# Scan layer of a two-layer metaformer: silus parted around the copy of B, output projection at steps 8 and 9, raw blocks of the next chunk begun at step 14

## What was changed

Output projection: both halves now come at step 8 on TensorE, the second after the first half's sum; the residual sums (`to_result`) move on VectorE into the scans of steps 8 and 9, between the second and the third block (before: after step 8 and after step 13). The store moves from step 13 to 12. Silus: the one of xc stays after the decays of step 4's turn, that of the gate moves behind the copy of B of step 5's. Softplus terms: log and back of blocks 1 and 2 move ahead of the copy of B at steps 9 and 10. Normalization (`variances`, `normalize`), transposes and `to_u` come a step earlier. Raw blocks: block 0 of the next chunk is projected at step 14 and read at step 15, block 1 projected at step 15 and read at step 0, and the rest follow up to step 3 instead of step 4.

```diff
                         spread_out(n + 1, i - 9)
-                    if i == 13 and not first:
+                    if i == 12 and not first:
                         store(n - 1)
...
-            def scan(n, i, prepare):
+            def scan(n, i, finish, prepare):
                 u = n * N + i
...
                     if j == DVE_J:
+                        if i in (8, 9) and finish:
+                            to_result(n - 1, i - 8)
                         if i in (10, 11, 12) and prepare:
...
                         to_gated(n - 1)
-                    scan(n, i, not last)
+                    scan(n, i, not first, not last)
                     if i == 8 and not (isinstance(n, int) and n + 2 >= COUNT):
                         statistics(n + 2)
-                    if i == 8 and not first:
-                        to_result(n - 1, 0)
-                    if i == 13 and not first:
-                        to_result(n - 1, 1)
-
             over_chunks(dve, body, 2)
...
-            def silus(m):
+            def silu_of_xc(m):
                 act.wait_ge(raw_read, (m + 1) * 2 * JB)
...
                 s_.activation(xc[:], raw[:, 0, :, :], ACT.Silu).then_inc(xc_ready, 1)
+
+            def silu_of_gate(m):
                 s_.activation(slot(gate, m, 2).rearrange("p s j t -> p (s j) t"), raw[:, 1, :, :], ACT.Silu
...
                 to_raw(0, k)
-            silus(0)
+            silu_of_xc(0)
+            silu_of_gate(0)
             to_dbc(0)
...
             copy_b(0, 1)
+            to_raw(1, 0)
...
                         if i == 0:
-                            to_raw(n + 1, 0)
-                        if i == 2:
+                            to_raw(n + 1, 1)
+                        if i == 1:
                             to_raw(n + 1, 3)
-                        if i == 4:
+                        if i == 3:
                             to_raw(n + 1, 5)
...
                         if i == 9:
-                            to_back(n + 1, BLOCK_0, 1)
-                    if i == 15 and more:
+                            to_log(n + 1, BLOCKS_1_2, 2)
+                        if i == 10:
+                            to_back(n + 1, BLOCKS_1_2, 2)
+                    if i == 14 and more:
                         to_u(n + 2, 1)
...
                         copy_b(n + 1, i + 2 - N)
+                    if i == 5 and not last:
+                        silu_of_gate(n + 1)
                     if i in (10, 11, 12) and not last:
...
                         if i == 0:
-                            to_raw(n + 1, 1)
-                        if i == 1:
                             to_raw(n + 1, 2)
-                        if i == 3:
+                        if i == 2:
                             to_raw(n + 1, 4)
                         if i == 4:
-                            silus(n + 1)
+                            silu_of_xc(n + 1)
                         if i == 6:
...
                         if i == 9:
-                            to_log(n + 1, BLOCKS_1_2, 2)
-                        if i == 10:
-                            to_back(n + 1, BLOCKS_1_2, 2)
+                            to_back(n + 1, BLOCK_0, 1)
                     if i == 10 and more:
                         guess_root(n + 2)
-                    if i == 12 and more:
+                    if i == 11 and more:
                         normalize(n + 2)
-                    if i == 14 and more:
+                    if i == 13 and more:
                         to_u(n + 2, 0)
+                    if i == 15 and more:
+                        to_raw(n + 2, 0)
...
                         inflow_of(n + 1, i + 2 - N)
-                    if i == 9 and more:
+                    if i == 8 and more:
                         variances(n + 2)
...
                     pe.wait_ge(normed_ready, m + 1)
-                    if not (isinstance(m, int) and m <= 2):
-                        pe.wait_ge(result_ready, m * 2 - 2)
                     wait_past(pe, delta_ready, m * JB)
...
             project_in(1, 0)
+            project_in(1, 1)
...
                 for i in range(N):
-                    if not last:
-                        if i == 0:
-                            project_in(n + 1, 1)
-                            project_in(n + 1, 2)
-                        if i == 1:
-                            project_in(n + 1, 3)
+                    if not last and i == 0:
+                        project_in(n + 1, 2)
+                        project_in(n + 1, 3)
                     if i == 1 and not first:
...
                     if not last:
+                        if i == 1:
+                            project_in(n + 1, 4)
                         if i == 2:
-                            project_in(n + 1, 4)
-                        if i == 4:
                             project_in(n + 1, 5)
...
                     if i == 8 and not first:
-                        if last:
-                            pe.wait_ge(result_ready, n * 2)
-                        else:
+                        if not last:
                             pe.wait_ge(v_read, (n + 2) * JB)
                         project_out(n - 1, 0)
+                        pe.wait_ge(result_ready, n * 2 + 1)
+                        project_out(n - 1, 1)
                     if i in (9, 10, 11) and not last:
                         if i == 9 and not first:
-                            pe.wait_ge(result_ready, n * 2 + 1)
+                            pe.wait_ge(result_ready, n * 2 + 2)
                         sum_delta(n + 1, i - 9)
...
                         accumulate(n, (i - 3) // 2)
-                    if i == 12 and not first:
-                        if last:
-                            pe.wait_ge(result_ready, n * 2 + 1)
-                        else:
-                            pe.wait_ge(delta_ready, (n + 2) * JB)
-                            pe.wait_ge(dx_ready, (n + 2) * JB)
-                        project_out(n - 1, 1)
-                    if i == 14 and more:
+                    if i == 13 and more:
                         transpose(n + 2, 0)
                         transpose(n + 2, 1)
+                    if i == 14 and more:
+                        project_in(n + 2, 0)
                     if i == 15:
...
                         if more:
-                            project_in(n + 2, 0)
+                            project_in(n + 2, 1)
```

## What the kernel has to compute

```python
# x: (16, 64, 64, 96) -> u: (16, 4096, 96) after a layer norm; d_inner 192, d_state 16, dt_rank 6
xz = einsum('blc,ec->ble', u, W_in);  xs, z = split(xz, 2)
xp = pad(xs, 2 tokens in front)
xc = silu(sum(xp[:, k:k + L, :] * conv_w[:, k] for k in range(3)) + conv_b)
dbc = einsum('bld,ed->ble', xc, W_x)           # dt, Bm, Cm
delta = softplus(einsum('blr,dr->bld', dt, W_dt) + b_dt)
dA = exp(delta[..., None] * A);  dBu = delta[..., None] * Bm[:, :, None, :] * xc[..., None]
h = dA_t * h + dBu_t;  y_t = einsum('bdn,bn->bd', h, C_t)      # along the 4096 tokens
y = (y + xc * D) * silu(z)
x = x + einsum('bld,cd->blc', y, W_out)
```

## Where the time went without the edit

| what | value |
|---|---|
| time, median of 3 runs | 11566.33 us (11565.73 to 11575.51) |
| the profiled execution's own time, and its span | 11578.62 us, 11576.8 us |
| TensorE busy, share of the span | 9080.4 us, 78% |
| VectorE busy | 7575.8 us, 65% |
| ScalarE busy | 5943.1 us, 51% |
| GpSimd busy | 5720.3 us, 49% |
| scans on VectorE (L1106) | 3072 of 1265 ns, 3733.3 us |
| inflow product on VectorE (L1090) | 1024 of 1220 ns, 1249.5 us, idle before it 621.9 us |
| product with C on GpSimd (L1385) | 1024 of 3442 ns, 3524.4 us |

### Profiler output for the unedited kernel

How to read it: one execution, slowest core, us unless ns; L and a number is a source line. 1 busy time by engine, 2 the same in 40 slices (tenths; PEclk the granted TensorE clock), 3 DMA queues, 4 the chain that set the end, 5 groups by cost and what they waited for, 6 DMA issues and landing times. The chain is left out here.

```text
span 11576.8 us, 164190 instructions
## 1 busy us (share of the span) xinstructions
PE 9080.4 (78%) x43276; PEld 5036.1 (44%) x43276; DVE 7575.8 (65%) x11084; ACT 5943.1 (51%) x10022; POOL 5720.3 (49%) x4357
## 2 busy tenths in 40 slices
PE   8999999999997556777777777777777777777655
PEld 6777777777775332222222222222222222222233
DVE  3232232323324977888888888888888888888899
ACT  2332233233233546666666666666666666666555
POOL 0000000000001336777777777777777777777633
PEclk9998999899897668888888888888888888888766
DMA  1100100110111223444344444344443344443322
GB/s 24 27 16 16 33 16 16 24 25 16 22 22 42 80 68 115 123 124 120 117 122 124 124 123 119 117 124 124 124 122 118 117 125 124 124 122 117 100 80 77
DMA packets 759627, 976.11 MB, mean 84 GB/s; under 512 B 295857, under 2 KB 394930, under 8 KB 759570
## 3 DMA queue, kind: packets, MB, share of 16 engines
q1 hardware_dynamic: 759570, 975.48, 29.6%
HBM read 664.74 MB, written 109.05 MB: 67 GB/s over the span
## 5 line engine op out<-in xcount | busy, mean ns | idle before, releaser
L1106 DVE TENSOR_TENSOR_SCAN mamba_state<-mamba_ps,mamba_carry,mamba_inflow 128x512 f32<-128x512 f32 x3072 | 3733.3, 1265 | 179.9 <-ACT mamba_ps L1243 178.9
L1385 POOL TENSOR_TENSOR mamba_state<-mamba_state,mamba_c_all 128x1536 f32<-128x1536 f32 x1024 | 3524.4, 3442 | 188.1 <-POOL mamba_carry L1380 188.1
L1243 ACT ACTIVATE mamba_ps<-mamba_spread,mamba_a_neg 128x512 f32 (+1 forms) x3072 | 1972.7, 682 | 896.5 <-DVE mamba_state L1106 886.4
L379 POOL COPY conv_staged<-conv_wide 64x480 f32 x320 | 185.0, 581 | 3351.6 <-PE conv_ps L399 1657.3
L1474 PE MATMUL mamba_ps<-mamba_state,mamba_fold 128*64 128x512 f32 x6144 | 1676.0, 688 | 38.7 <-POOL mamba_state L1385 38.7
L1090 DVE TENSOR_TENSOR mamba_inflow<-mamba_spread,mamba_ps 128x1024 f32<-128x1024 f32 x1024 | 1249.5, 1220 | 621.9 <-ACT mamba_ps L1232 538.9
L1364 POOL TENSOR_TENSOR mamba_inflow<-mamba_spread,mamba_b_all 128x512 f32<-128x512 f32 x1024 | 1303.5, 1273 | 2.3 <-DMA mamba_spread<-mamba_raw 2.3
L247 DVE COPY conv_fine<-conv_ps 96x500 f32<-96x500 f32 x160 | 107.9, 675 | 1554.7 <-PE conv_ps L420 1506.1
L420 PE MATMUL conv_ps<-conv_w_sq,conv_square 128*100 128x96 f32 x9600 | 1111.1, 252 | 0.0
L320 ACT ACTIVATE conv_square<-conv_ps 128x500 f32<-128x500 f32 x960 | 563.8, 587 | 1040.9 <-PE conv_ps L408 1040.9
L1430 PE MATMUL mamba_ps<-mamba_u_t,mamba_w_taps 96*64 96x512 f32 x2304 | 886.9, 736 | 115.2 <-ACT mamba_raw L1188 112.7
(11 more groups left out here) (131 smaller groups left out, 13421.8 us busy)
## 6 DMA issues: line engine op xcount, KB each, us to landing
mamba_b_all<-bc_rows SPq DMA_DIRECT2D x2048, 128.0 KB, 2.8
mamba_c_all<-bc_rows SPq DMA_DIRECT2D x2048, 128.0 KB, 2.8
mamba_spread<-mamba_raw SPq DMA_DIRECT2D x768, 256.0 KB, 4.0
mlp_tok<-x SPq DMA_DIRECT2D x256, 192.0 KB, 2.4
conv_normed<-in_x SPq DMA_DIRECT2D x16, 1536.0 KB, 16.7
conv_image<-in_x SPq DMA_DIRECT2D x16, 1536.0 KB, 10.1
x<-conv_image SPq DMA_DIRECT2D x16, 1536.0 KB, 9.4
x<-mlp_tok SPq DMA_DIRECT2D x128, 192.0 KB, 1.9
```

The lines of the kernel that those rows point to most:

```text
L1106: v.tensor_tensor_scan(state[:, i % STATES, j, :], ps[:, DECAY_BANK + j, :], inflow[:, i % 2, j, :], start, ALU.mult, ALU.add).then_inc(st ...
L1243: ins = s_.activation(ps[:, DECAY_BANK + j, :], spread_of(n, i % 2, 0)[:, j, :], ACT.Exp, scale=a_neg[:, j, i // 2:i // 2 + 1])
L1385: g_.tensor_tensor(state[:, i % STATES, :, :], state[:, i % STATES, :, :], c_all[:, i % C_SLOTS, :].unsqueeze(1).to_broadcast([128, JB, T] ...
```

## Timing with the edit

New time over old: 1.0063, so slower.

The changed kernel took 11646.99 us (median of 4 runs, 11630.4 to 11654.07) against 11570.92 us for the kernel before (11565.73 to 11579.77): a ratio of 1.0063, with a 95% interval of 1.0045 to 1.008. It is slower by 0.6%, where a gain of 2% was forecast. The profiled execution took 11645.63 us, its span is 11643.8 us (before: 11576.8).

The account below looks back on a forecast made before the run. VectorE was taken to bound the scan layer. Terms of -2.5, -1.4, -3.3 and +3.2 gave -4.0 us per chunk, -256 us in 64; less some for bank 7 collisions, a 226 us gain: 11340 us, range 11210 to 11520.

Parts of the forecast that it names:

- VectorE bounds the layer: Scan layer: VectorE is busy 83.09 of 102.40 us per chunk; the change can win only its 19.3 us idle.
- The early residual sum: Step 8: the first residual sum moves ahead of the third scan; its wait grows from 1.76 to 5.0 us, losing 3.2.
- `back` made before the copy of B: Second dx block: its 4.24 us wait comes from TensorE's sum waiting for `back`; making that earlier wins 3.3 us per chunk.
- the forecast sum of -256 us: Whole scan layer: -2.5 - 1.4 - 3.3 + 3.2 = -4.0 us per chunk, in 64 chunks -256 us.
- the terms for the copies and decays: Gains per chunk of about 2.5 us at step 0 and 1.4 us before step 6.
- The 2.5 us of the first raw block's wait at the chunk's start: Step 0: projecting and reading that block earlier removes the 2.15 us wait for B's copy and a little of its neighbours.
- The 1.4 us for the skip product ahead of step 6: Before step 6: ScalarE's 1.40 us wait for the skip product, which now comes earlier, is counted as gain.
- Parting the silus saves nothing by itself: Before step 6: the copy comes forward, but the decays still follow the second silu, so parting counts no gain.
- The way to the other side: Step 8's two projections delay all delta sums, each dx block waits 2 us more: 11630 us; chance of slower 0.11.

## Afterwards

### Why the prediction was wrong

The measured outcome, 76 us slower (70.6 in the scan layer), is the sum of a gain of 426 us and two losses that make up 497. The main cause of the slowing is the first residual sum between the second and third scans of step 8. VectorE reaches that place before the output projection is done and waits 5.4 us per chunk instead of 1.8 (346.4 against 118.0 us in all). With this part alone in the kernel before, the scan layer became 209.1 us longer; with the sum alone put back behind the scan, the changed kernel's layer became 208.1 us shorter and the kernel took 11477.3 us. The forecast had this loss.

The second loss, which it did not have, is the order of the softplus terms: `back` of block 0, one of the terms that TensorE adds up to delta, went behind the decays on ScalarE, and the first dx block (delta times xc, on VectorE) waits 3.6 to 5.1 us. With that term alone moved forward again the layer became 145.9 us shorter and the kernel took 11543.2 us. With both put right the layer was 497.0 us shorter and the kernel took 11189.1 us, a ratio of 0.964 to the kernel before. So all the rest of the change is worth 3.6%. Of these 426 us in the layer, the earlier raw blocks are worth 54.6 and the parted silus nothing. How the other 372 us divide among the earlier transposes, the early terms of blocks 1 and 2 and the projections' new place was not run.

Point by point:

- VectorE bounds the layer, and the change can only win or lose its idle time. Right: between the changed kernel and the one with both put right the layer fell by 497 us, and VectorE's waits at two instructions by 499.
- The early residual sum loses 3.2 us per chunk. Right: the sum's wait grew from 1.84 to 5.41 us, 3.6 per chunk.
- `back` made before the copy of B wins 3.3 us per chunk, by taking away the 4.24 us at the second dx block. This is the step that failed. That wait did fall to 0.75 us, but the sum of the waits at all dx blocks rose from 265.7 to 376.1 us, 1.7 per chunk more, so the term was off by 5.0 us per chunk, or 320 us in 64. It had been read for blocks 1 and 2 alone. The diff swaps the two groups: block 0's `back` goes to the end of step 9's turn, behind decays that need the scans of step 9, and the delta sum of block 0, the first of the three, needs it. With block 0's term left early and the residual sum late, the dx waits fell to 109.8 us, a gain of 2.4 us per chunk, so for blocks 1 and 2 the reading was sound. With this term put right, the forecast sum of -256 us becomes +64, beside a measured +71 in the layer. That it comes so near is in part luck: the terms for the copies and decays were short by 0.9 us of gain per chunk, the residual sum's by 0.4 of loss, and 0.6 of small gaps, waits for its own scans and cut scans was in no term.
- The 2.5 us of the first raw block's wait at the chunk's start, laid to the earlier raw blocks. The wait went, but steps 0 to 2 together wait only 1.4 us less (3.7 before, 2.2 after), and the cause was wrong. With the raw blocks put back (and both losses put right) this wait stayed away; by the trace that is due to the transposes a step earlier, which were not run alone. The early raw blocks themselves cost 2.2 us per chunk in steps 0 to 2.
- The 1.4 us for the skip product ahead of step 6. Right in size and cause: VectorE's waits there fell from 4.2 to 2.7 us per chunk, and were 4.1 again when, with both losses put right, the raw blocks were put back. All in all the raw blocks' new places won only 0.85 us per chunk (54.6 in 64). The size of both terms together, 3.9 us, was near partly by luck: copy, decays and gate together waited 304 us less, 4.8 per chunk, and 1.8 of that is a wait at step 3 that no term counted.
- Parting the silus saves nothing by itself. Right: with them together again the layer took 6089.9 instead of 6090.0 us.
- The way to the other side, later delta sums with 2 us more at each dx block and 11630 us in all. It named the right place and nearly the time, but was held unlikely, and laid the delay to the two projections at step 8. With the output projection's part alone dx waited only 24.5 us more in all; it was the order of `back` that delayed the deltas, and with `back` alone put right the early sum still kept nearly half of that delay in place. So its time was near by luck.

### What to carry to other kernels

Where an engine in order takes a short dependent piece between two parts of its main work, find by the timeline when the producer ends and set the piece behind that moment: behind one more scan and the statistics meant 3.3 us per chunk here, and the early wait also held up ScalarE, which needed the scan behind it. When a diff regroups several small pieces, follow each of them to its first consumer, the first block above all; the wait that is taken from the second may come back at the first. A wait that changes its releaser (copy to decays) is not yet a wait saved: add up both rows. And two losses on one chain need not add: put right singly they gave 208 and 146 us, together 497.

### What the runs showed of the hardware

The fold (the matmuls that sum the states into banks 0 to 2) ahead of the output projection ran at about half the clock. Windows view of the kernel after (stretch, length, busy us of each engine, granted clock, DMA share, GB/s), one fold, the fold ahead of the output projection, the projection:

```profile
6062.71:6065.40 2.69, 2.69 (x13) 0.77 (x12) 2.27 (x2) 1.23 (x3) 1.67 (x2) 1.00 0.14 49
6074.27:6079.40 5.13, 5.13 (x14) 1.25 (x13) 2.46 (x2) 4.62 (x8) 2.59 (x2) 0.53 0.36 107
6079.40:6082.50 3.10, 3.10 (x14) 2.87 (x12) 0.00 (x0) 0.00 (x0) 0.00 (x0) 1.00 0.13 38
```

A fold of twelve matmuls took 2.69 us at a granted clock of 1.00 (the level of 2.4 GHz) and 5.13 us at 0.53 (nearly all at 1.2 GHz). Between the two folds TensorE had idled 2.30 and 1.35 us for ScalarE's `logs`, with single matmul pairs between them; in the projection right behind the slow fold the clock was back. In the kernel before the fold at this place took 4.64 us, in the one with both losses put right 4.59, so of the 3.6 us by which the sum's wait grew the clock can explain 0.5 at most. By an estimate from these rows (5.13 - 2.69), some 2.4 us of the changed kernel's wait of 5.5 are paid to it. The Trainium skill (TensorE: Matmul & The Clock Gate, "What's actually happening") also has only these two levels; the durations at 1.00 and 0.53 agree with it.

A switch of ScalarE's function table cost 1.30 us, with nothing behind it. In the changed kernel the load of 1.28 us starts at 6055.04 and the silu at 6056.34, the load back at 6059.73 and the next decay at 6061.03.
